# Moving two heads' weight loads from behind the first image unit to behind the last, in a two-layer spectral and whitening kernel

**Profile.** The page is one execution under the profiler, slowest core; times in us unless marked ns, Lnnn a source line. Parts: engine busy times, 40 slices in busy tenths (PEclk is TensorE's granted clock), DMA queues, the critical chain, the costliest instruction groups (busy, mean ns, idle before and its releaser), DMA issues.

```text
span 3549.2 us, 230090 instructions
## 1 busy us (share of the span) xinstructions
PE 2906.7 (82%) x98565; PEld 2043.7 (58%) x98565; DVE 2531.4 (71%) x4358; ACT 1146.2 (32%) x2860; POOL 1121.2 (32%) x1434
## 2 busy tenths in 40 slices
PE   4888888888887342466499999999999999999998
PEld 2555555555554331122277777777777777777776
DVE  2777777777777335655477777777777777777777
ACT  0222222222221221000144444444444444444444
POOL 2666666666666112455111111111111111111111
PEclk7999999999999555699799999999999999999999
DMA  9999999999998661699388888888888888888887
GB/s 217 323 330 331 328 331 328 328 331 330 327 328 261 87 91 19 197 339 338 121 302 301 300 303 301 301 301 303 300 301 301 303 301 301 301 303 301 301 302 278
DMA packets 630257, 1001.81 MB, mean 282 GB/s; under 512 B 103712, under 2 KB 464176, under 8 KB 630192
## 3 DMA queue, kind: packets, MB, share of 16 engines
q1 hardware_dynamic: 528816, 912.44, 78.3%
q10 hardware_dynamic: 101376, 88.39, 8.7%
HBM read 639.40 MB, written 361.28 MB: 282 GB/s over the span
## 4 chain that ended last, share of the span: by engine, by line
PE 49%; issue 15%; ACT 14%; ACTq 10%; DMA 6%; DVE 5%; SPq 2%; DVEq 0%; POOL 0%; POOLq 0%
PE bank L593 15%; ACT reg L645 13%; PE bank L584 11%; ACTq L653 6%; PE bank L421 5%; DMA reg<-xh_d 5%; PE bank L432 5%; PE bank L440 3%; PE bank L454 3%; PE bank L564 2%; PE bank L501 2%; PE bank L525 2%; SPq L293 1%; ACT xh L645 1%; PE bank L463 1%
## 5 line engine op out<-in xcount | busy, mean ns | idle before, releaser
L645 ACT ACTIVATE reg<-bank 128x512 f32<-128x512 f32 (+3 forms) x1696 | 844.9, 529 | 1100.9 <-PE bank L593 941.3
L1064 DVE STREAM_TRANSPOSE reg<-bank 128x256 f32<-128x256 f32 x2048 | 737.9, 417 | 336.7 <-PE bank L610 336.7
L768 POOL TENSOR_TENSOR reg<-reg 128x512 f32<-128x512 f32 x512 | 690.0, 1348 | 442.2 <-PE bank L432 386.9
L1068 DVE SCALAR_TENSOR_TENSOR reg<-reg,m,mwhit 128x1024 f32<-128x1024 f32 x512 | 657.6, 1284 | 72.1 <-DVE reg L1064 38.1
L593 PE MATMUL bank<-tab,reg 64*128 64x256 f32 x4096 | 691.9, 404 | 0.0
L822 POOL TENSOR_TENSOR reg<-reg,tab 128x64 f32<-128x64 f32 x512 | 164.2, 321 | 1550.2 <-ACT reg L645 828.5
L854 DVE TENSOR_TENSOR reg<-reg 128x512 f32<-128x512 f32 x512 | 529.1, 1034 | 55.2 <-DMA reg<-in_x_dram 29.7
L610 PE MATMUL bank<-reg 32*32 32x128 f32 x32768 | 547.4, 279 | 1.7 <-DVE reg L1064 1.7
L610 PEld LDWEIGHTS bank<-reg 32*32 32x32 f32 x32768 | 370.8, 103 | 210.3 <-issue 171.5
L584 PE MATMUL bank<-tab,reg 64*128 64x64 f32 x8704 | 443.5, 235 | 46.2 <-ACT reg L645 46.1
L593 PEld LDWEIGHTS bank<-tab,reg 64*128 64x128 f32 x4096 | 458.2, 187 | 27.8 <-issue 0.7
(11 more groups left out here) (121 smaller groups left out, 1760.0 us busy)
## 6 DMA issues: line engine op xcount, KB each, us to landing
reg<-in_x_dram SPq DMA_DIRECT2D x256, 1024.0 KB, 8.4
reg<-in_x_dram SPq DMA_DIRECT2D x512, 512.0 KB, 3.9
out_dram<-reg SPq DMA_DIRECT2D x512, 512.0 KB, 2.9
xh_d<-xh ACTq DMA_DIRECT2D x128, 512.0 KB, 7.0
reg<-xh_d SPq DMA_DIRECT2D x128, 512.0 KB, 5.9
gram_d<-gram ACTq DMA_DIRECT2D x64, 256.0 KB
reg<-gram_d SPq DMA_DIRECT2D x64, 256.0 KB, 5.1
spec_d<-psu ACTq DMA_DIRECT2D x512, 8.5 KB
```

Of the source, the lines that this page charges most:

```text
L645: copy = lambda o, i, **k: nc.scalar.activation(o, i, ACT.Copy, **k)
L768: nc.gpsimd.tensor_tensor(out=halves[:, q % 2, 1], in0=x_in[:, 2 * q:2 * q + 2, 0], in1=x_in[:, 2 * q:2 * q + 2, 1], op=ALU.subtract).then ...
L1064: ins = v.transpose(o_sb[:, q].rearrange("p n (f w) -> p f n w", f=2)[:, :, :, BL * j:BL * j + BL], bank[4 + j][:, 0:W].rearrange("p (f n ...
L1068: v.scalar_tensor_tensor(out=o_sb[:, q], in0=o_sb[:, q], scalar=m1[:, ds(t * 4 + q, 1)], in1=mwhit[:, :].unsqueeze(1).to_broadcast([P, 4, W]),
```

**Old kernel.**

| what | value |
|---|---|
| time, median of 3 runs | 3546.78 us (3540.39 to 3562.65) |
| profiled execution: its own time, its span | 3551.07 us, 3549.2 us |
| TensorE matmul busy | 2906.7 us (82%) |
| VectorE busy | 2531.4 us (71%) |
| ScalarE, GpSimd busy | 1146.2 us, 1121.2 us (32% each) |
| moved | 1001.81 MB, mean 282 GB/s |
| steady first pass, 300 to 600 us | 330 GB/s, TensorE busy 261.63 of 300 us, granted clock 1.00 |
| 0 to 50 us | 220 GB/s, TensorE busy 18.97 of 50 us, granted clock 0.77 |

**Task.**

```python
def _L0_conv_ref(x, weight_re, weight_im, bias):
    ...
    weight = weight_re + 1j * weight_im          # (4, 16, 16, 32, 17)
    x_freq = jnp.fft.rfft2(x, axes=(-2, -1))
    ...
    core = jnp.einsum('bhixy,hioxy->bhoxy', xf[:, :, :, :m_x, :m_y], weight[:, :, :, :m_x, :m_y])
    ...
    x_out = jnp.fft.irfft2(out_freq, s=(H, W), axes=(-2, -1))
    return x_out + bias

def _L1_conv_ref(x):
    ...
    x_flat = jnp.transpose(x, (3, 0, 1, 2)).reshape(c, -1)
    mean = jnp.mean(x_flat, axis=1, keepdims=True)
    f = x_flat - mean
    fg = f.reshape(groups, M_PER_GROUP, -1)
    cov = jnp.einsum('gmn,gkn->gmk', fg, fg) / denom
    ...
    f_hat = jnp.einsum('gmk,gkn->gmn', inv_sqrt, fg)
    ...

x = x + _L0_conv_ref(_gn(x), L0_conv_weight_re, L0_conv_weight_im, L0_conv_bias)
x = x + _L1_conv_ref(_gn(x))
```

**Change tried.** The 32 loads of the weights of heads 0 and 1 stood in SyncE's queue between the loads of the first unit and those of the second. They now stand behind the loads of the last unit, ahead of the loads of the modes. Nothing else is changed.

```diff
             loads(0)
+            with sp.Fori(1, NU) as u:
+                loads(u)
             weights_load(0)
             weights_load(1)
-            with sp.Fori(1, NU) as u:
-                loads(u)
             def modes_load(h):
```

**Estimate beforehand.** The prediction took the first pass's start to be bound by its one queue of loads. From 3546.8 us it took 28 us gained in front and added 4 us at the end: 3523 us, range 3508 to 3540 us.

**After the run.** About level: a run takes 0.38% less time than it did.

The changed kernel takes 3535.68 us, median of 11 runs (3528.67 to 3540.95 us); the kernel before takes 3545.82 us in the 11 runs beside it (3540.39 to 3562.65 us). The ratio of the means of the 11 runs, 3548.6 and 3535.0 us, is 0.9962, with a 95% interval of 0.9951 to 0.9974: a gain of 13.5 us, between 9.2 and 17.4 us. The medians lie 10.1 us apart. The profiled execution of the changed kernel has a span of 3535.0 us.

What follows compares the result with a forecast made beforehand.

Steps and rivals of the forecast that it cites:

- the gain in front is about 28 us: Start of the first pass: removing 34.25 us of weight loads, less a 4 to 7 us buffer wait, gains about 28 us.
- The wait put in its place: Load queue in front: waiting for the first quarter of the buffer replaces the weight loads, estimated at 4 to 7 us.
- The ramp "taken as unchanged": The ramp behind the gain in front, at the start of the first pass, was assumed to stay unchanged.
- I charge 4 us: End of the pass: cost of weights behind the last image load, from partly hidden overrun and some store contention, 4 us.
- overrun of the load queue by 5.7 us: End of the pass: 34.25 us of weights exceed 28.5 us of idle queue by 5.7 us, about 3 us hidden.
- some contention with the last stores: End of the pass: weights contend somewhat with the last unit's stores; included in the 4 us charge, not sized alone.
- The strongest way to the other side: End of the pass: weights delay last image loads and spectrum stores by 34.25 us, modes wait behind, giving 3553 us.

**Why the direction and the range held and the sum did not.**

The forecast was 3523 us, in a range of 3508 to 3540 us: 28 us gained in front, 4 us lost at the end. The medians are 3535.68 us against 3545.82 us; by the means of the runs the gain is 13.5 us (9.2 to 17.4 us). The range held because it was wide: the result lies 12.7 us above the sum and 4.3 us under the range's upper end. In front the mechanism was right in the main and the term too large: 20.9 us, not 28 us. At the end the term was too small, 7.6 us in place of 4 us, and the mechanism was right only in part. Here the front goes from the start to VectorE's diagonal sum of the first unit (which falls in the middle of the second unit), and the end from the last unit's sum to VectorE's first product on the modes. The gains are differences of two profiles of either kernel.

**Main cause.** The change gains because TensorE no longer waits for the second unit's image behind the weights. That wait was 15.0 us in one profile of the kernel before and 19.0 us in the other; after the change there is none. Beyond this the first unit on TensorE is 6.6 us shorter without weight loads beside it (31.6 and 32.8 us before, 25.2 and 26.1 us after), and the beginning of the second is 2.6 us longer; together that is the 20.9 us. It is no more because TensorE was still busy with the first unit during most of the 34.25 us of weight loads. The change loses 7.6 us of the gain again at the end of the pass. The two together, 13.3 us, are in line with the timed gain of 13.5 us.

**The front: "the gain in front is about 28 us".** The 28 us were the 34.25 us of weight loads less 4 to 7 us of waiting for a free part of the image buffer. This step took time freed in the queue for time gained. The wait put in its place was right: the loads go on at 15.8 us, 5.6 us after the 10.16 us at which the weights had begun. But the second unit can't begin on TensorE before the first one is through. Before the change TensorE worked on the first unit from 9.6 to 41.2 us, and only the stretch from there to 56.22 us was spent waiting for the image. The trace of the kernel before held this number; the sum was built from the queue's rows and not from the engine that waits on the queue.

**Why the first unit lasts so long.** In the changed kernel a steady unit takes about 17 us, the first two some 25 to 32 us each. TensorE then has gaps of mostly 2 to 4 us that end on nothing but issue, 17.6 us up to 100 us, while a steady unit has 0.3 us. With one more unit written out in front of TensorE's loop, the same work and loads, these gaps were 28.5 us, 6 more packets of instructions were moved and the third unit's sum came at 111.04 us in place of 96.77 us. Every gap of 1 us or more in the first 100 us ended 1.2 to 2.0 us after a packet of instructions was through. So the first passage through the instructions sets the pace, not the loads. A lower clock comes along with it: 723 matmuls took 18.15 us at a mean granted clock of 0.79 (in turns 0.50 and 1.00) there, and 14.75 us at 1.00 in the next stretch. The Trainium skill, "Runtime: NRT & Kernel Launch", section Instruction fetch mechanics, says that an engine's instructions are refilled in blocks of 16 KiB over a DMA queue of their own; the trace agrees, with 55 packets for 0.90 MB on one instruction queue. The page calls the cost mostly hidden; here it is not, by the gaps behind the packets, and the measurement decides.

**Why it lasts longer beside the weights.** With only one head's weights left in front, TensorE waited for no image after the first, but its gaps grew from 17.6 to 26.3 us and the first sum came 10.4 us later. The weights' transfers, at a DMA share of 1.16 to 1.25, run beside these instruction packets. Between 20 and 40 us, with weights beside it, a packet took 1.5 to 1.8 us, in the changed kernel 1.0 to 1.1 us. Slower packets are a part of the longer gaps; how the rest comes about is not shown. Nor does more weight mean more delay: the first unit took 37.0 us beside one head's weights, 31.6 and 32.8 us beside both.

**The ramp "taken as unchanged"** (the units behind the gap in front) was right within the spread of the profiles from the first sum on: the first two diagonal sums stand 24.9 and 25.3 us apart before, 24.8 and 23.4 us after. The 2.6 us by which the second unit's beginning got longer were not foreseen.

**The end: "I charge 4 us".** The forecast saw an overrun of the load queue by 5.7 us, about 3 us of it hidden, and some contention with the last stores. There was no overrun: the weights needed 30.8 us and the queue then stood idle for 8.0 us, waiting for the spectra. The loss had two sources. The larger, 4.6 us, was a collision of engines that the forecast did not look for. Head 1's weights now land while VectorE makes the inverse root, GpSimd starts its sign multiplication then, and a VectorE product of 0.69 us took 5.92 us beside it (5.64 us in a second profile). With this multiplication moved behind VectorE's work alone, the stretch from the last unit's sum to the first product on the modes went from 27.4 and 26.8 us to 22.5 us, against 19.8 and 19.3 us before the change. The Trainium skill, "SBUF — State Buffer", section Who interferes with whom, says that a VectorE instruction with two inputs in SBUF contends with a GpSimd instruction that reads SBUF, and that the later one is blocked until the other is done. The trace agrees: VectorE's product started at 1146.90 us and ended at 1152.82 us, GpSimd's ran from 1146.67 to 1152.51 us. The other 3 us or so went to transfers, the contention that the forecast had charged for: VectorE waited 3.3 us for the spectrum stores of the last unit but one, at a DMA share of 1.22 to 1.23, where before it had waited 0.9 us, for TensorE.

**The strongest way to the other side**, in which the weights hold up the last stores by their full 34.25 us, did not happen: the stores came later, but by less than 10 us. From the last unit's sum to the loads of the modes it took 17.1 and 14.9 us in place of 7.3 us.

**Not the change's doing, as far as shown.** The first pair of profiles differs by 9.9 us in the covariance stage as well. The changed kernel alone shows 262.2 and 270.3 us there, at granted clocks of 0.96 and 0.91. Whether the 63 units between the first and the last sum are slower by some 3.7 us stays open.

**What to carry to other kernels.**

A transfer taken out of a queue gains, in the main, what the engine behind the queue waited for it (17.0 of 20.9 us here), not the time that it held the queue (34.25 us); read that wait from the engine's own rows. When a load is moved, look also at what its landing starts: here it started a GpSimd instruction beside a VectorE chain that was on the critical path. Slack at the start of a kernel, where engines go through new instructions, hides a transfer only in part: the first unit took 31.6 and 32.8 us beside both heads' weights, 37.0 us beside one head's, and 25.2 and 26.1 us beside none.

**What was not expected of the hardware.**

- Instructions run for the first time cost TensorE gaps of up to 4.5 us each, 17.6 us in the first 100 us, and one more written-out unit cost 10.9 us more of them. The gaps of 1 us or more ended 1.2 to 2.0 us after a packet of 16 KB on an instruction queue was through. From 100 to 1100 us, in the loop, no instruction packet was moved.
- With one head's weight loads beside it the same first passage had 26.3 us of gaps up to 100 us.
- A VectorE product of 0.69 us took 5.92 us beside a GpSimd instruction of 5.84 us that had started 0.23 us earlier.
